# Decoder with twelve sublayers: five work items of an attention pair take other places in the orders of TensorE, ScalarE and VectorE

## Time and profile before

| | |
|---|---|
| median of 3 executions | 2880.6 us (2871.43 to 2880.66) |
| profiled execution: its time / its span | 2871.43 us / 2869.7 us |
| TensorE (PE) busy | 2384.7 us, 83% |
| VectorE (DVE) busy | 1887.7 us, 66% |
| ScalarE (ACT) busy | 1526.9 us, 53% |
| this attention pair in the span | about 1060 to 1475 us |
| in it, 1071 to 1471 us: PE, DVE, ACT busy | 368.3, 266.4, 192.0 of 400 us |
| longest waits in it behind TensorE on VectorE | small transposes 83.7 us, reductions 47.0 us |
| starts of the scores of five items in a row, second attention | 1402.34, 1407.67, 1413.48, 1419.54, 1425.38 us |
| the same, causal attention, four items | 1200.60, 1207.30, 1213.49, 1220.15 us |

### The profile page before, as it was taken

One profiled execution on the slowest core, in us unless ns is written; L12 is line 12 of the kernel. 1 busy time (PEld: TensorE's weight loads), 2 busy tenths in 40 slices (PEclk: granted clock), 3 DMA queues, 4 the chain that ended last, 5 costly groups with the idle time before them and its releaser, 6 DMA issues. The chain is left out here.

```text
span 2869.7 us, 50282 instructions
## 1 busy us (share of the span) xinstructions
PE 2384.7 (83%) x19274; PEld 1412.7 (49%) x19274; DVE 1887.7 (66%) x3902; ACT 1526.9 (53%) x3150; POOL 465.2 (16%) x438
## 2 busy tenths in 40 slices
PE   6888879999959978999969999789978996466565
PEld 3555546666634433336644444356654563344443
DVE  7898845555568755667754654478874225988883
ACT  5776737777722214445534444378862332566664
POOL 2333421111100011122200000021114004001100
PEclk9998979999979989999979999889987997678787
DMA  2000010000010001001110000110011111000000
GB/s 66 2 2 2 2 41 5 8 9 5 1 41 1 0 9 57 12 23 36 37 30 1 1 1 0 41 65 9 9 47 45 35 35 52 1 12 30 16 30 12
DMA packets 47840, 59.37 MB, mean 21 GB/s; under 512 B 10667, under 2 KB 33268, under 8 KB 46580
## 3 DMA queue, kind: packets, MB, share of 16 engines
q1 hardware_dynamic: 45556, 51.95, 6.0%
q0 software_dynamic: 2048, 4.20, 0.5%
HBM read 39.61 MB, written 9.18 MB: 17 GB/s over the span
## 5 line engine op out<-in xcount | busy, mean ns | idle before, releaser
L130 POOL TENSOR_TENSOR l_rstd<-l_moments,const_minus_half 128x4 f32<-128x4 f32 x88 | 105.3, 1196 | 1147.8 <-DVE l_moments L124 1142.8
L3302 DVE SCALAR_TENSOR_TENSOR l_mix<-l_decay,l_cb 128x1024 f32<-128x1024 f32 x128 | 172.3, 1358 | 36.8 <-ACT l_decay L3180 35.8
L3180 ACT ACTIVATE l_decay<-l_p_ring 128x1024 f32<-128x1024 f32 x128 | 129.9, 1022 | 98.0 <-PE l_p_ring L3054 96.6
L883 DVE TENSOR_REDUCE l_top<-l_ring 128x8 f32<-128x1024 f32 x128 | 150.7, 1220 | 47.0 <-PE l_ring L695 47.0
L350 ACT ACTIVATE l_probs<-l_probs,l_minus_top 128x128 f32<-128x128 f32 x512 | 156.8, 393 | 33.6 <-DVE l_minus_top L410 33.6
L1268 DVE TENSOR_REDUCE l_minus_top<-l_p_score 128x4 f32<-128x1024 f32 x64 | 78.2, 1224 | 132.3 <-PE l_p_score L1097 130.9
L2333 DVE TENSOR_TENSOR l_hidden<-l_act_out,l_p_spread 128x512 f32<-128x512 f32 x128 | 85.6, 683 | 100.6 <-ACT l_act_out L2169 100.1
L1995 PE MATMUL l_p_out<-l_hidden,w_wd 128*128 128x512 f32 x256 | 133.3, 603 | 12.9 <-DVE l_hidden L2333 12.5
L2169 ACT ACTIVATE l_act_out<-l_p_gate,w_eb 128x512 f32<-128x512 f32 x128 | 86.4, 686 | 100.1 <-PE l_p_gate L1977 99.7
L1977 PE MATMUL l_p_gate<-l_h_t,w_wg 128*128 128x512 f32 x256 | 133.9, 606 | 0.0
L4016 DVE TENSOR_TENSOR l_srt<-l_srt 128x1024 f32<-128x1024 f32 (+3 forms) x112 | 115.0, 1027 | 13.0 <-ACT l_srt L3873 11.1
(11 more groups left out here) (547 smaller groups left out, 6165.7 us busy)
## 6 DMA issues: line engine op xcount, KB each, us to landing
l_c_t<-in_ctx_t SPq DMA_DIRECT2D x24, 256.0 KB, 2.8
l_q_rows<-l_q_t SPq DMA_DIRECT2D x64, 64.0 KB
l_rows_in<-l_zero SPq DMA_DIRECT2D x1, 2432.0 KB
l_tile_h<-l_rows_in SPq DMA_DIRECT2D x38, 64.0 KB, 1.9
l_rows_out<-l_tile_y SPq DMA_DIRECT2D x38, 64.0 KB, 1.5
w_mask<-in_mask SPq DMA_DIRECT2D x1, 2048.0 KB, 7.8
l_k_rows<-l_k_t SPq DMA_DIRECT2D x32, 64.0 KB
w_wg<-in_l2f_wg SPq DMA_DIRECT2D x1, 2048.0 KB
```

The lines of the kernel that those rows point to most:

```text
L130: return nc.gpsimd.tensor_tensor(rstd[:, :], moments[:, :, 1], minus_half[:, 0:moments.shape[1]], ALU.pow)
L883: nc.vector.tensor_reduce(top[:, b % 2, half * HALF:(half + 1) * HALF, 0], s, AX.X, ALU.max)\
L3180: nc.scalar.activation(decay[:, g % RING, :, :], p_ring[slot % 2][:, :, :], ACT.Exp).then_inc(evicted, 1)
L3302: nc.vector.scalar_tensor_tensor(mix[:, g % RING, :, :], decay[:, g % RING, :, :], 1.0, bcast(cb[:, i % 2, n // 4, :], [T, QH, T], 1), ALU ...
```

```diff
@@ -569,7 +569,7 @@
-        TURN_H, QUERIES, KEYS, VALUES, PROJECT = 0, 2, 4, 5, 6
+        TURN_H, QUERIES, KEYS, VALUES, PROJECT = 1, 3, 4, 5, 7
@@ -780,8 +780,6 @@
                         values(b - 2)
                     if b < NBT:
                         prepare(i + 1, 2 * u)
-                        if 2 * u == PROJECT and i >= 1:
-                            project(i - 1)
                     if 1 <= b <= NBT:
                         turned_scores(b - 1)
                     turn_small(b)
@@ -789,6 +787,8 @@
                         turn_out(b - 2)
                     if b < NBT:
                         prepare(i + 1, 2 * u + 1)
+                        if 2 * u + 1 == PROJECT and i >= 1:
+                            project(i - 1)
                 project(NGT - 1)
@@ -927,19 +927,21 @@
                 for b in range(NBT + LAG):
                     i, u = divmod(b, GROUP)
                     if b < NBT:
-                        if u == 3 and i + 1 < NGT:
-                            copy_values(i + 1)
                         reduce(b)
                     copy_small(b)
                     if 2 <= b < NBT + 2:
                         divide(b - 2)
                     if b < NBT:
+                        if u == 0 and i >= 2:
+                            add_output(i - 2)
                         if u == 1 and i + 2 < NGT:
                             norm_stats(i + 2)
                         if u == 2 and i + 2 < NGT:
                             norm_apply(i + 2)
-                        if u == 3 and i >= 1:
-                            add_output(i - 1)
+                        if u == 3 and i + 1 < NGT:
+                            copy_values(i + 1)
+                    if b == NBT:
+                        add_output(NGT - 2)
                 add_output(NGT - 1)
```

## The result

| | before | changed |
|---|---|---|
| median | 2880.3 us | 2944.33 us (2942.06 to 2949.5) |
| profiled execution: its time / its span | 2871.43 / 2869.7 us | 2954.78 / 2953.0 us |
| PE busy | 2384.7 us | 2435.8 us |
| first scores of item 0 to those of item 63 | 394.6 us | 469.25 us |
| a group of four items, second attention (groups 11 to 13) | 23.04 us | 30.72 us |

The ratio is 1.0235 (95% interval 1.0215 to 1.0255); the quotient of the two medians, 1.0222, lies inside the interval. The two profiled executions lie further apart, as one is the fastest on record of the kernel before and the other the slowest of the changed one: 83.3 us between the spans, of which 74.65 lie in this attention pair.

The account below looks back on a forecast made before the run. In-order TensorE was taken to pace the attention pair. Waits of 23 us in the second attention, 15 in the causal and about 4 in transition sum to 42 us, all unrecovered: 2922 us, range 2900 to 2955.

Parts of the forecast that it names:

- the wait on the addition: End of a group's first item: turn_h waits for add_output behind the division; +2.0 us in five second-attention groups.
- the one on the values: End of the fourth item: project waits for copy_values behind the division; +1.9 us in seven second-attention groups.
- In the causal attention: Same two waits without bias or mask step: 1.4 and 1.0 us, six and seven times, 15 us.
- The groups in transition: Groups between the causal and second attention: predicted to add about 4 us.
- The late places: Products moved from ahead of the turned scores to the item's end: save about what they cost there.
- The prediction's way to a faster kernel: Emptied slots save some 0.5 us in 60 items, both waits covered: about 2855 us; faster by over 0.5%: 0.06.
- a rival that could take 30 us or more: New TensorE idle stretches often lower its granted clock: another 30 us or more lost, near 2955; no separate chance given.

## Why the prediction was right in direction, and short mainly by the clock

**The main cause.** VectorE reaches add_output and copy_values only behind the division of an item, at whose end TensorE, which works in order, needs them. The transpose of the normed rows waited 13 times for the addition (21.3 us) and the projection 14 times for the copied values (20.3 us), in the middle of a serial loop from scores to maxima to exponentials to the next scores. With both VectorE items moved ahead of the item's reduction, and the products left in their new places, the kernel took 2877.03 us beside 2883.84 for the kernel before, instead of 2.35% more. This was forecast, and it is shown.

**The size of the waits held.** The prediction worked out +2.0 us for the wait on the addition and +1.9 us for the one on the values in a group of the second attention, 3.9 together; with the clock kept up by filler products, groups grew from 23.04 to 26.49, 3.45 us. In the causal attention it said 1.4 and 1.0 us. With only the addition left late, causal groups took 27.33 us, with only the values left late 27.00, with neither 25.90: 1.43 and 1.10 us.

**Two smaller terms were off.** The groups in transition, the last causal one and the first of the second attention, were put at 4 us together; they grew from 26.56 to 32.98 and from 23.43 to 32.16 us, 15 us, at clocks of 0.86 and 0.77. And the sum let the causal projection wait seven times, where it waited six.

**The late places were sized at zero.** The prediction held that a product at an item's end costs what it saves ahead of the turned scores. With VectorE's two items moved ahead and the products late, groups took 25.90 and 22.88 us against 26.45 and 23.04 in the kernel before, 0.55 and 0.16 us less; the addition also lies elsewhere in that kernel than before the change, so the late places have not been shown to be the whole reason. Over the whole pair nothing of it is left in the two profiles, 396.0 against 394.6 us, because the first two groups took longer (see the open points). The prediction's way to a faster kernel, 0.5 us in 60 items with both waits covered, did not come; its own numbers would give 2851 us rather than 2855, and three slots of a group are emptied, not four.

**The term left out of the sum was the clock.** The forecast was 42 us and 2922 us; measured were 64 us and 2944.33 us. The sum priced idle time alone; the clock stood beside it as a rival that could take 30 us or more. That rival came true. With products that nobody reads filling these idle stretches, and VectorE's late items unchanged, the clock stayed at 1.00, two groups fell from 61.44 to 52.97 us and the kernel from a ratio of 1.0235 to 1.0147, 25 us, uncertain by some 8. That covers the missing 22 us. What is left with the clock kept up, 1.47% or 42 us, has the size of the prediction's sum; that it is so close is in part luck, as the transition took more than its term and the filling left the causal groups as they were, some of them at a lower clock (29.73 to 30.01 us against 28.43). The kernel before held the hint in its own trace: after 2.92 us of idleness, eight products took 2.09 us that 50 us later took 1.14.

```profile
1108.80 0.73 PE L674 MATMUL l_ring<-l_causal_k,l_ident_b 64*64 64x512 bf16 x8 [2.92 <-issue]
1109.45 2.09 PE L724 MATMUL l_ring<-l_q_rows,l_k_rows 9*128 9x512 f32 x8
...
1158.16 1.14 PE L724 MATMUL l_ring<-l_q_rows,l_k_rows 9*128 9x512 f32 x8
```

The Trainium skill, in "TensorE: Matmul & The Clock Gate", section "Part 1: The HAM clock gate", states that TensorE's clock is gated to half, 1.2 GHz, when the engine has been idle and back to 2.4 GHz when busy. The rows agree with the two levels: 1.92 and 1.03 us for the same eight products. Its section "A second HAM failure mode: psum-queue depth-cycling" tells of a kernel that idled briefly and often between groups of products and so swung between the levels; the groups here, at a mean of 0.78 with stretches at full speed between the slow ones, are of that kind.

**What stays open.** In the first two groups the profiled kernel before took 57.33 us, and all five kernels with the late places 62.0 to 66.1. In the first of them the clock was 0.91 before and 0.70 to 0.78 in all five; in all five TensorE idled 2.47 us ahead of the first small transpose, in the kernel before, which has the transposes of the normed rows in front of it, 1.43 us. In the second of these groups TensorE waits for a transfer of row maxima while the next layer's weights are loaded, in the changed kernel 4.43 us. All five agree, which points to the late places, but there is one profile of the kernel before and no run that tests it. With both VectorE items ahead the kernel as a whole still took 0.9973 of the time before, so this costs little in the end. Nor is it settled why the causal attention, which idled 1.36 and 0.86 us in each group, mostly kept its clock (28.43 us a group, clock 1.00) and in some groups didn't (30.02 us).

## What to carry to other kernels

When a piece of work moves in one engine's order, look up the semaphore that it waits for and ask whether its producer now comes earlier or later in the same iteration than the consumer; a wait ahead of a piece of work holds up everything behind it on an in-order engine. Put the producer at the head of its engine's item, not at the end: here that alone was worth 2.6% of the kernel. Look at what the granted clock did behind idle stretches of the same length in the trace at hand, and price a new one as its length plus the slow products behind it: here 3.45 us of waiting brought 4.23 us of halved clock with it.

## What the runs showed of the hardware

Idle stretches of about 2 us were followed by slow products. From the end of the causal attention on, this holds for all 26 waits of 1.89 to 2.09 us on the addition or the copied values, in the changed kernel and the two kernels with one item moved ahead. In the groups with filled stretches that took 26.48 or 26.49 us the clock stayed at 1.00. In the group shown above the products are slow from 1442.66 us on, in part still at 1447.80, and at full speed from 1449.21 on. The filling was six 128x512 bf16 products of 1.47 us, which left 0.46 and 0.17 us idle.

How soon the slow products came, and how long they lasted, varied behind stretches of the same length. After the wait in the following row the projection still ran at full speed, 1.13 us instead of 2.05, and the next scores did not:

```profile
1372.25 1.13 PE L667 MATMUL l_p_misc<-w_x_wo,l_small_t 128*128 128x128 f32 x8 [1.89 <-DVE l_v_pad L871]
...
1373.68 1.93 PE L695 MATMUL l_ring<-l_spread_k,l_q_t 32*128 32x512 f32 x8
```

With one of the two waits a group instead of both, groups of the second attention varied from 25.2 to 30.4 us in one execution (addition late) and from 25.0 to 26.8 us in another (values late). With both, five groups in a row were even to 0.01 us, and the one ahead of them, where the wait on the addition was 1.36 us, took 26.81 us. Waits of 1.36 us were followed by slow transposes in some cases (1.09 us at 1322.45) and not in others (0.63 us at 1353.60).
